# Segment maxima and sums of an eight-head softmax over sorted edges: one scan each way, joined by one exchange of strip ends

## The edit

Each pass scans once forward and once backward from neutral values. Both ends of each strip go through one hop, in which one short scan chains the last values forward and another chains the first values backward. The values that come back are then merged into each head by `scalar_tensor_tensor` operations, where flags say which places belong to the run that crosses the strip's border. These flags are made ahead of the first pass. The mask between the forward and the backward scans is gone: the backward scan takes the maximum within a run, for sums as well.

```diff
@@ -744,17 +744,18 @@
     s.absent = m.w2[0:NS, 6:8, :].rearrange("p a c -> p (a c)")
     s.dst = m.sel[0:NS, 8:12, :].rearrange("p a c -> p (a c)")
     sm = m.small
-    s.ends = sm[0:NS, 0:8]
-    s.start = sm[0:NS, 8:16]
+    s.ends = sm[0:NS, 0:16].rearrange("p (h i) -> p h i", i=2)
     s.whole = sm[0:NS, 16:18]
     s.first_f = sm[0:NS, 18:20]
     s.about = sm[0:NS, 20:28].rearrange("p (a b) -> p a b", a=2)
     s.through4 = sm[0:NS, 32:48].rearrange("p (a b) -> p a b", a=4)
     s.around = sm[0:NS, 28:30]
-    s.wide = sm[0:NS, 144:160].rearrange("p (w h) -> p w h", h=H0)
+    s.wide = sm[0:NS, 48:64].rearrange("p (w h) -> p w h", h=H0)
     s.row = m.sb("strip_row", [H0, 5, 112])
-    s.ended, s.scanned = s.row[:, 0, :], s.row[:, 1, :]
-    s.through = s.row[:, 2:5, :]
+    s.scanned = [s.row[:, 0, :], sm[0:H0, 64:176]]
+    s.through = s.row[:, 1:5, :]
+    s.in_first, s.in_last, s.ends_apart, s.first_apart, s.last_apart = (
+        m.sel[0:NS, 4 * i:4 * i + 4, :].rearrange("p a c -> p (a c)") for i in range(5))
     s.dst_turned = Turns(m.sem("strip_dst_turned"))
     s.around_in = Turns(m.sem("strip_around_in"))
     s.around_out = Turns(m.sem("strip_around_out"))
@@ -827,7 +828,8 @@
     s.whole_in.receive(dve)
     step.mark(dve.tensor_scalar(s.through[:, 0, 0:NS], m.banks[3][0:H0, 0:NS], -1.0, BIG, ALU.add, ALU.mult))
     step.mark(dve.tensor_copy(s.through[:, 1, 0:NS], m.banks[3][0:H0, 0:NS]))
-    step(dve.tensor_copy(s.through[:, 2, 0:NS], m.banks[3][0:H0, 128:128 + NS]))
+    step.mark(dve.tensor_copy(s.through[:, 2, 0:NS], m.banks[3][0:H0, 128:128 + NS]))
+    step(dve.tensor_scalar(s.through[:, 3, 0:NS], m.banks[3][0:H0, 128:128 + NS], -1.0, BIG, ALU.add, ALU.mult))
 
 
 def strips_tensor(m, pe, heads):
@@ -838,13 +840,18 @@
         for b in range(FB):
             last = pe.transpose(m.banks[h][0:NS, b * P:(b + 1) * P], scores[:, b::FB, h], m.ident)
         s.turned.send(last)
-    for n in range(4):
+    for _ in range(2):
 
         s.ends_out.receive(pe)
-        s.ends_in.send(pe.transpose(m.banks[0][0:heads, 0:NS], s.ends[:, 0:heads], m.ident[0:NS, 0:NS]))
+        for side in range(2):
+            last = pe.transpose(m.banks[0][0:heads, side * P:side * P + NS], s.ends[:, :, side], m.ident[0:NS, 0:NS])
+        s.ends_in.send(last)
         s.scans_out.receive(pe)
-        moved = s.scanned[0:heads, 0:NS] if n % 2 == 0 else s.scanned[0:heads, 1:NS + 1]
-        s.scans_in.send(pe.transpose(m.banks[1][0:NS, 0:heads], moved, m.ident[0:heads, 0:heads]))
+        for side in range(2):
+            last = pe.transpose(m.banks[1][0:NS, side * heads:(side + 1) * heads],
+                                s.scanned[0][:, 1:NS + 1] if side else s.scanned[1][:, 0:NS],
+                                m.ident[0:heads, 0:heads])
+        s.scans_in.send(last)
     x = s.arrays[0]
     for h in range(heads):
         s.attention.receive(pe)
@@ -885,44 +892,43 @@
             step.mark(dve.tensor_tensor_scan(out[:, h, way], flag[:, way], x[:, h, way], first, *ops))
         step.wait()
 
-    def starts(values, through, ops, zero, rev=False):
-
-        s.ends_out.send(dve.tensor_copy(s.ends[:, 0:heads], values))
+    def over_runs(x, apart, ops, through, flags, zero):
+
+        run(on, x, apart, ops, zero)
+        run(back, on, s.ends_apart, (ALU.add, ALU.max), -BIG, rev=True)
+        s.ends_out.send(dve.tensor_copy(s.ends, back[:, :, 0:SL:SL - 1]))
+        step.mark(dve.memset(s.scanned[0][:, NS:NS + 1], zero))
+        step(dve.memset(s.scanned[1][:, 0:1], zero))
         s.ends_in.receive(dve)
-        step(dve.tensor_copy(s.ended[0:heads, 0:NS], m.banks[0][0:heads, 0:NS]))
-        through = through[0:heads, 0:NS]
-        if rev:
-            step(dve.memset(s.scanned[0:heads, NS:NS + 1], zero))
-            s.scans_out.send(dve.tensor_tensor_scan(s.scanned[0:heads, 0:NS][:, ::-1], through[:, ::-1],
-                                                    s.ended[0:heads, 0:NS][:, ::-1], zero, *ops))
-        else:
-            step(dve.memset(s.scanned[0:heads, 0:1], zero))
-            s.scans_out.send(dve.tensor_tensor_scan(s.scanned[0:heads, 1:NS + 1], through,
-                                                    s.ended[0:heads, 0:NS], zero, *ops))
+        firsts, lasts = (m.banks[0][0:heads, side * P:side * P + NS] for side in range(2))
+        step.mark(dve.tensor_tensor_scan(s.scanned[1][:, 1:NS + 1], through[0], lasts, zero, *ops))
+        s.scans_out.send(dve.tensor_tensor_scan(s.scanned[0][:, 0:NS][:, ::-1], through[1][:, ::-1],
+                                                firsts[:, ::-1], zero, *ops))
         s.scans_in.receive(dve)
-        step(dve.tensor_copy(s.start[:, 0:heads], m.banks[1][0:NS, 0:heads]))
-        return s.start
-
-    def over_runs(x, flag, ops, through, zero):
-
-        run(on, x, flag, ops, zero)
-        run(on, x, flag, ops, starts(on[:, :, SL - 1], through, ops, zero))
-
-        step(dve.scalar_tensor_tensor(on, each(m.has_next), 0.0, on, ALU.is_equal, ALU.mult))
-        ops = (ALU.mult, ALU.add)
-        run(back, on, m.has_next, ops, 0.0, rev=True)
-        run(back, on, m.has_next, ops, starts(back[:, :, 0], s.through[:, 2], ops, 0.0, rev=True), rev=True)
-
+        for side, (out, of) in enumerate(((on, back), (back, on))):
+            for h in range(heads):
+                step.mark(dve.scalar_tensor_tensor(out[:, h], flags[side],
+                                                   m.banks[1][0:NS, side * heads + h:side * heads + h + 1],
+                                                   of[:, h], *ops))
+            step.wait()
+
+    apart = (-1.0, BIG, ALU.add, ALU.mult)
+    step.mark(dve.tensor_scalar(s.ends_apart, m.has_next, *apart))
+    step.mark(dve.tensor_tensor_scan(s.in_first, m.goes_on, m.goes_on, 1.0, ALU.mult, ALU.min))
+    step(dve.tensor_tensor_scan(s.in_last[:, ::-1], m.has_next[:, ::-1], m.has_next[:, ::-1], 1.0, ALU.mult, ALU.min))
+    step.mark(dve.tensor_scalar(s.first_apart, s.in_first, *apart))
+    step.mark(dve.tensor_scalar(s.last_apart, s.in_last, *apart))
+    whole_first, first01, last01, whole_last = (s.through[:, i, 0:NS] for i in range(4))
     s.taken.receive(dve, heads)
 
     step(dve.tensor_tensor(x, x, each(s.given), ALU.mult))
     step(dve.tensor_tensor(x, x, each(s.absent), ALU.add))
-    over_runs(x, m.at_start, (ALU.add, ALU.max), s.through[:, 0], -BIG)
+    over_runs(x, m.at_start, (ALU.add, ALU.max), (whole_first, whole_last), (s.first_apart, s.last_apart), -BIG)
     for h in range(heads):
         s.shifted.send(dve.tensor_tensor(x[:, h], x[:, h], back[:, h], ALU.subtract))
     s.grown.receive(dve, heads)
     step(dve.tensor_tensor(x, x, each(s.given), ALU.mult))
-    over_runs(x, m.goes_on, (ALU.mult, ALU.add), s.through[:, 1], 0.0)
+    over_runs(x, m.goes_on, (ALU.mult, ALU.add), (first01, last01), (s.in_first, s.in_last), 0.0)
     step(dve.tensor_scalar(back, back, least, None, ALU.max))
     for h in range(heads):
         step(dve.reciprocal(back[:, h], back[:, h]))
```

## The computation

```python
scores = jnp.einsum('ehd,ehd->eh', q[dst], k[src] + ep[:, None, :]) * scale
scores = scores * ew[:, None]
m = jax.ops.segment_max(scores, dst, num_segments=n)
ex = jnp.exp(scores - m[dst])
s = jax.ops.segment_sum(ex, dst, num_segments=n)
attn = ex / s[dst]
out = jax.ops.segment_sum(attn[:, :, None] * v[src], dst, num_segments=n)
```

## The kernel as it stood

| | us |
|---|---|
| median of 3 runs | 5437.42 |
| lowest and highest run | 5435.83, 5438.79 |
| profiled execution, its time | 5446.19 |
| profiled execution, its span | 5444.4 |
| busy: TensorE, VectorE | 3655.4, 3586.2 |
| busy: ScalarE, GpSimd | 2321.8, 2989.6 |

### Profiler output for the unedited kernel

One profiled execution on the slowest core, in us unless ns is written; L12 is line 12 of the kernel. 1 busy time (PEld: TensorE's weight loads), 2 busy tenths in 40 slices (PEclk: granted clock), 3 DMA queues, 4 the chain that ended last, 5 costly groups with the idle time before them and its releaser, 6 DMA issues.

```text
span 5444.4 us, 82206 instructions
## 1 busy us (share of the span) xinstructions
PE 3655.4 (67%) x20638; PEld 3331.5 (61%) x20638; DVE 3586.2 (66%) x8195; ACT 2321.8 (43%) x5545; POOL 2989.6 (55%) x3142
## 2 busy tenths in 40 slices
PE   5798862666416556860688844578885888758886
PEld 3797862555306555650678733478774777757776
DVE  3865543777796555225688857468885788848887
ACT  3011112444324333441566620366663666556664
POOL 0177774777717774000777700077772777547773
PEclk9555556888758778985677766777776777767777
DMA  3233317877503332003666620166663666446663
GB/s 102 72 99 85 89 43 131 226 222 227 148 17 104 105 104 89 0 6 70 143 148 147 147 59 1 45 151 147 147 138 80 146 148 147 103 118 145 148 145 88
DMA packets 716945, 609.76 MB, mean 112 GB/s; under 512 B 471192, under 2 KB 611851, under 8 KB 715760
## 3 DMA queue, kind: packets, MB, share of 16 engines
q0 software_dynamic: 140800, 357.94, 24.8%
q1 hardware_dynamic: 575841, 248.42, 20.4%
HBM read 563.62 MB, written 42.34 MB: 111 GB/s over the span
## 4 chain that ended last, share of the span: by engine, by line
POOL 29%; PE 23%; DVE 16%; issue 16%; ACT 8%; DMA 4%; DVEq 2%; SPq 2%; ACTq 0%; POOLq 0%; PEldq 0%
POOL sb_rows L522 13%; PE bank_low L1988 9%; POOL sorted_edges L487 8%; POOL sb_rows L1873 6%; DVE sb_sums L2087 4%; ACT sb_sel L1920 3%; PE bank_low L1258 3%; PE bank_high L1972 2%; POOL sb_h L1873 2%; PE bank_high L1529 2%; ACT sb_sel L1923 1%; DVE sb_sums L885 1%; PE bank_low L1540 1%; PE bank_high L1988 1%; ACT sb_sums L1931 1%
## 5 line engine op out<-in xcount | busy, mean ns | idle before, releaser
L1873 POOL DMA_INDIRECT sb_rows<-row_table,sb_src_i x1120 | 1061.8, 948 | 1373.8 <-DMA dst_table<-sb_w 1033.5
L1972 PE MATMUL bank_high<-sb_sums 128*128 128x4 f32 x3520 | 549.5, 282 | 250.7 <-ACT sb_sums L1932 176.6
L1873 POOL DMA_INDIRECT sb_h<-row_table,sb_src_i x640 | 606.9, 948 | 195.2 <-issue 188.8
L1972 PEld LDWEIGHTS bank_high<-sb_sums 128*128 128x128 f32 x3520 | 530.8, 233 | 258.0 <-issue 239.7
L2087 DVE TENSOR_TENSOR sb_sums<-sb_sums,bank_low 128x256 f32 x1320 | 555.3, 421 | 190.8 <-PE bank_low L1988 75.3
L1988 PE MATMUL bank_low<-sb_sel,sb_rows 128*128 128x128 f32 x3360 | 602.0, 356 | 98.8 <-ACT sb_sel L1923 72.8
L1988 PEld LDWEIGHTS bank_low<-sb_sel,sb_rows 128*128 128x128 f32 x3360 | 575.4, 267 | 102.1 <-ACT sb_sel L1923 73.0
L522 POOL DMA_INDIRECT sb_rows<-v_table,sb_src_i x440 | 438.7, 997 | 239.8 <-issue 132.9
L1920 ACT ACTIVATE sb_sel<-sb_w 128x128 f32<-128x128 f32 x1760 | 556.3, 387 | 0.0
L522 POOL DMA_INDIRECT sb_rows<-k_table,sb_src_i x440 | 417.4, 949 | 194.1 <-issue 130.9
L487 POOL DMA_INDIRECT sorted_edges<-sb_sums x440 | 448.4, 1019 | 126.3 <-issue 117.1
(11 more groups left out here) (397 smaller groups left out, 7524.8 us busy)
## 6 DMA issues: line engine op xcount, KB each, us to landing
sb_sums<-q_table SPq DMA_DIRECT2D x440, 128.0 KB
sb_sums<-loc_rows SPq DMA_DIRECT2D x440, 128.0 KB
sb_rows<-in_dst_row SPq DMA_DIRECT2D x55, 512.0 KB, 3.8
sb_sums<-dst_table SPq DMA_DIRECT2D x1760, 2.0 KB
sb_edge<-run_flags SPq DMA_DIRECT2D x272, 84.0 KB
sb_rows<-row_table,sb_src_i POOLq DMA_INDIRECT x1120
sb_rows<-in_efT SPq DMA_DIRECT2D x55, 260.0 KB
row_table<-sb_h SPq DMA_DIRECT2D x4, 2843.8 KB
```

What stands on the lines that cost most here:

```text
L1873: pool.indirect_dma_start(out=ring_rows(m, t, 1)[:, 0, :], out_offset=None, in_=m.row_table[:, :], in_offset=bass.IndirectOffsetOnAxis(ap= ...
L1972: last = pe.matmul(f.reached[:, g * KF + k - CHUNKS[c][0], :], f.turned[:, g % 3, k, :], f.window[:, g % J, k, :], start=True, stop=True)
```

## Timing with the edit

The kernel now needs 0.57% less time.

The changed kernel takes 5407.17 us (median of 6 runs, 5406.51 to 5408.79) against 5437.85 us for the kernel before (6 runs, 5435.83 to 5442.94). The ratio is 0.9943 with a 95% interval of 0.9933 to 0.9953: 30.7 us less. The forecast was 5407.5 us.

A forecast was written before the change was run, and what follows sets the result against it. VectorE's serial work between scores and aggregation was taken as the bound: a pass falls from 45.6 to 18.1 + 1.9 + 10.6 = 30.6 us, two passes save 30 us, giving 5407.5 us, range 5400 to 5415.

The forecast's parts named there:

- VectorE alone sets this stage, so its time counts one for one: Between scores and aggregation every other engine waits for VectorE, so its loss or gain reaches the end nearly one for one.
- Halved scans: In each pass, two of four batches of eight scans remain, taking 18.1 us.
- The mask goes: In each pass, the masking operation over all heads, 4.42 us, is absent from the new sum.
- Merges at 0.66 us each: Sixteen one-head merges added per pass cost about 10.6 us, from 0.61 us apiece plus 0.06 for a pointer operand.
- One hop at 1.9 us: One hop per pass remains of two at about 2.0 us; it loses two copies, gains a short scan and transposes.
- The preparation of flags is free where it stands: Ahead of the wait for the scores, an estimated 3.6 us of flag operations fit VectorE's 6.1 us idle, costing nothing.
- A merge of 1.7 us as the way to a slower kernel: Merges reading their scalar from PSUM take 1.7 us; 32 give back 33 us, kernel 5441 us; slower by over 0.2%: 0.02.
- Another clock behind the stage: The stage behind, starting sooner after a short TensorE idle, could get another clock, moving the sum a few us either way.

## Looking back

### Why the prediction was right

The main cause of the 30.7 us is that VectorE's unbroken chain of work between the scores and the aggregation became 29.2 us shorter, from 45.55 to 30.97 us in each of two passes, and that nothing else held the kernel while they ran. Doing every batch of eight scans twice in the changed kernel brought 36.2 us back (5443.41 us), which is four times the 9.06 us that a batch takes; in one profile the stage grew by 35.1 us, with 1.0 us less ahead of its scans.

Point by point:

- **VectorE alone sets this stage, so its time counts one for one.** Held for the passes, though the reading behind it was loose. The forecast said that every other engine waits for VectorE there, from GpSimd's halt of 105.8 us, and that VectorE runs without a gap from one batch of scans to the next. The halt starts at 1524.08, with the end of the first pass; before that GpSimd gathers beside it. The timeline has a gap of 2.0 us between batches at each hop, where VectorE waits twice for TensorE's transposes, and the forecast's own sum counts these hops. Four extra batches of scans, 36.2 us of work, cost 36.2 us of time. The front of the stage hangs on TensorE: its second sixteen transposes of the scores took 2.05 us at a granted clock of 0.92 in the profile with the scans doubled, and 3.13 us at 0.60 in that of the changed kernel.
- **Halved scans.** Held. The forecast kept two batches of 18.1 us per pass; they took 9.04 and 9.03 us. The Trainium skill, page "DVE: opcode table, instruction layouts, handler registers and perf-mode slots", section "6. Datapath and trigger behaviour", says that the built-in `tensor_tensor_scan` runs at half throughput. The trace comes near that, with a factor of 1.8: a scan of 512 columns took 1201 ns and a plain two-operand operation of 512 columns 699 ns, and in a batch they cost 1.13 and 0.63 us apiece (9.04 and 5.04 us for eight). A merge, at 0.68 us, pays in place of a scan at 1.13.
- **The mask goes.** Held. The kernel before without its mask took 5427.75 us, 10.6 us less (6.5 to 17 by the interval), with 9.0 us seen in the stage, where two operations of 4.42 us had stood.
- **Merges at 0.66 us each.** The step that was mis-sized, by little: they cost 0.68 us, 10.88 us for sixteen in place of 10.6. The make-up was right, two full operands (4.9 us for eight before the change) and a pointer operand (0.47 us for eight scans): unrounded, these give 10.74 us for sixteen, and 0.14 us is left without a cause. That is no more than the plain operations themselves differ: the same eight took 4.9 us in the kernel before and 5.04 in the changed one. With the scalars copied to SBUF first, sixteen merges took 10.81 us, so reading them from PSUM is not the difference.
- **One hop at 1.9 us.** It took 1.99 us, 0.1 more, and as long as a hop of the kernel before (1.98 us): the two copies that it lost did not show as a gain. Together with the merges the pass came to 30.97 us, not 30.6, and two passes saved 29.2 us, not 30. These two sizes are what the sum had wrong.
- **The preparation of flags is free where it stands.** Held. Its operations took 3.5 us inside a wait of which 3.24 us were left. Put behind the wait, they lengthened the stage by 3.3 us in one profile; the median rose by 1.1 us (5408.24 us), too little to tell from none.
- **A merge of 1.7 us as the way to a slower kernel.** It did not come: 0.68 us. No row of the kernel before stood behind the price of 1.7 us; it was near what the merges would have had to cost to use up the gain.
- **Another clock behind the stage.** A difference was seen, and next to nothing of it reached the time; that the stage's length caused it is not shown. The granted clock of 200 us of the aggregation was 0.80 in the changed kernel, 0.77 with every batch of scans done twice and 0.78 before, while the aggregation took 510.7, 511.0 and 512.7 us. GpSimd's gathers fill that stage: 161 of them in 200 us, 151.3 us busy and 0.30 us between two.

What stays open: the medians moved by 30.7 us and the stage, from the last reduction of the scores to the first use of attention, by 28.7 (160.4 to 131.7 us in one profile each). In the stage itself the sum closes: 29.2 us from the two passes, less 0.34 us that the scores came later after the last reduction and 0.14 us on eight subtractions. The other 2 us were not traced to a cause. The aggregation was 2.0 us longer in the profile of the kernel before (512.7 us) than in the changed kernel's, but it took 510.6 us once only the mask was gone, and that profiled execution was 8.3 us over its kernel's median, so scatter may be all of it. Nineteen runs of the kernel before lay between 5434.4 and 5442.2 us, and the interval of the ratio allows a gain of 26 to 36 us, so that the 0.3 us between forecast and result is partly luck: with the passes as they were measured the forecast would have been 0.8 us higher.

### What to carry to other kernels

Where a value has to be chained over pieces, scan each piece once from a neutral value, chain the ends of both directions in one exchange, and merge by flags: a second scan of 512 columns cost 1.13 us here, a merge 0.68. Price such a swap from the busy time of a whole batch divided by its count, not from the mean of one operation (0.75 us for a merge), as neighbours overlap. Flags that do not depend on the data of the stage belong ahead of its first wait: here their 3.5 us fitted into a wait of 6.1 us.

### What the runs showed of the hardware

- A pointer operand made a scan of 512 columns 0.06 us dearer (eight in 9.51 us in place of 9.04). Whether a merge reads its pointer operand from PSUM or from SBUF made 0.004 us (16 merges in 10.88 and 10.81 us).
- The two kinds of scan took the same time: eight by addition and maximum, or by multiplication and addition, forward or backward, took 9.03 or 9.04 us.
- An operation of GpSimd that issued a gather while VectorE ran a long plain two-operand operation ended only after that operation. In the changed kernel most gathers took 0.95 us, the longest 4.32, as this row for their line shows (duration in ns, shortest, median and longest):

```profile
L522 POOL DMA_INDIRECT sb_rows<-v_table,sb_src_i x440: 942/946/4316, 1451.2 to 2097.4; - x147
```

- In the timeline of the kernel before, two gathers took 4.80 and 4.16 us. Each began while VectorE ran one of the two operations of 4.4 us by which it sets the places without an edge, and each ended 0.82 us after that operation. It cost nothing here, as GpSimd was done with the gathers it may issue ahead and then halted for 105.8 us.

```profile
1470.02 4.42 DVE L918 TENSOR_TENSOR sb_sums<-sb_sums,sb_w 110x4096 f32<-110x4096 f32 x1 [6.08 <-ACT sb_sums L861]
1470.46 4.80 POOL L522 DMA_INDIRECT sb_rows<-v_table,sb_src_i  x1 [0.30 <-issue]
1474.48 4.43 DVE L919 TENSOR_TENSOR sb_sums<-sb_sums,sb_w 110x4096 f32<-110x4096 f32 x1
1475.57 4.16 POOL L522 DMA_INDIRECT sb_rows<-v_table,sb_src_i  x1 [0.30 <-issue]
```
